# A later turn of the row maxima and a first pass that runs one step less ahead, in a two-pass attention kernel

### Which function is being tuned?

```python
h = _layernorm(x, axis=-1) * (1 + ca) + sa
q, k, v = proj(Wq, bq), proj(Wk, bk), proj(Wv, bv)      # (4, 16, 1024, 8)
scores = jnp.einsum('bhqd,bhkd->bhqk', q, k) * scale
attn = jax.nn.softmax(scores, axis=-1)
ctx = jnp.einsum('bhqk,bhkd->bhqd', attn, v)
x = x + ga * (ctx.transpose(0, 2, 1, 3).reshape(bs, seq_len, HIDDEN) @ Wo + bo)
...
x = x + gb * _L0_ffn_ref(_layernorm(x, axis=-1) * (1 + cb) + sb, ...)
```

### What was edited?

Two constants change. `LEAD` is how many steps of the first pass lie ahead of a period's own ten at its start. With it, period 0 does the steps 14 to 25 (12 of them) instead of 14 to 26 (13), period 6 does four instead of three, and the last step of the next pair falls in group 3 of a period instead of group 2. In period 0 that step is in group 4 both times, and group 6 has one step instead of two. `TURN_AT` is the slot before which the next pair's maxima are turned: 14 instead of 12, group 7 instead of 6. ScalarE's copy moves with it, and so does the number of the score bank that each tile uses.

```diff
-LEAD = 7
+LEAD = 6
 DEN_AT = 16
 UK = 4
 UNITS = KT // UK
 UNIT_SLOTS = 2 * UK + 2
 SLOTS = UNITS * UNIT_SLOTS
 
-TURN_AT = UNIT_SLOTS + 2
+TURN_AT = UNIT_SLOTS + 4
```

### What did one profiled run look like?

How to read it: one execution, slowest core, us unless ns; L and a number is a source line. 1 busy time by engine, 2 the same in 40 slices (tenths; PEclk the granted TensorE clock), 3 DMA queues, 4 the chain that set the end, 5 groups by cost and what they waited for, 6 DMA issues and landing times.

```text
span 308.9 us, 5766 instructions; the slowest of 8 cores (304.5 to 308.9 us)
## 1 busy us (share of the span) xinstructions
PE 260.1 (84%) x2197; PEld 124.7 (40%) x2197; DVE 223.3 (72%) x333; ACT 184.5 (60%) x367; POOL 48.0 (16%) x88
## 2 busy tenths in 40 slices
PE   8778868999999999898887778988897886978795
PEld 3441121122222222232342355765565555645554
DVE  4457997899999999210078888986889498486552
ACT  2273054689899899786354256575376566525462
POOL 2000001012111211182002311330202033030000
PEclk9797995899999999797999999999999999799999
DMA  6254300515144100000005010000200110010001
GB/s 149 81 199 147 96 31 1 187 64 146 31 122 124 52 9 18 2 7 0 5 2 138 1 37 0 2 1 2 63 9 0 38 34 2 0 37 3 0 2 38
DMA packets 13618, 14.52 MB, mean 47 GB/s; under 512 B 2915, under 2 KB 10609, under 8 KB 13585
## 3 DMA queue, kind: packets, MB, share of 16 engines
q1 hardware_dynamic: 12727, 13.88, 15.8%
q10 hardware_dynamic: 864, 0.27, 0.4%
HBM read 8.31 MB, written 2.85 MB: 36 GB/s over the span
## 4 chain that ended last, share of the span: by engine, by line
PE 39%; DVE 29%; ACT 16%; issue 9%; DMA 2%; POOL 2%; ACTq 1%; DVEq 0%; POOLq 0%
PE big L693 9%; DVE half_max L1442 8%; ACT probs L1163 7%; PE big L680 5%; PE big L637 3%; DVE unit L1531 3%; DVE top L1560 3%; DVE turned L1542 3%; PE big L845 2%; DMA bias<-in_biases 2%; DVE turned L1553 2%; PE big L816 2%; PE big L702 2%; PE big L977 2%; DVE norms L1510 2%
## 5 line engine op out<-in xcount | busy, mean ns | idle before, releaser
L1442 DVE TENSOR_REDUCE half_max<-big 128x2 f32<-128x1024 f32 x80 | 92.5, 1218 | 6.9 <-PE big L637 6.5
L1163 ACT ACTIVATE probs<-big 128x512 f32<-128x512 f32 (+1 forms) x160 | 78.5, 557 | 11.6 <-PE big L680 9.6
L680 PE MATMUL big<-q_stack,k_stack 51*128 51x512 bf16 (+1 forms) x256 | 48.2, 301 | 2.1 <-ACT probs L1163 2.1
L693 PE MATMUL big<-probs,v_slots 128*16 128x290 f32 x512 | 46.3, 440 | 3.5 <-ACT head_out L1178 2.6
L637 PE MATMUL big<-k_stack,q_stack 48*128 48x512 bf16 x160 | 43.1, 406 | 6.7 <-DVE half_max L1442 5.7
L383 POOL TENSOR_TENSOR turn_sin<-unit,table 128x512 f32<-128x512 f32 x19 | 24.7, 1318 | 106.3 <-DVE unit L1531 106.3
L680 PEld LDWEIGHTS big<-q_stack,k_stack 51*128 51x128 bf16 x256 | 14.3, 96 | 36.2 <-ACT probs L1163 28.5
L1510 DVE TENSOR_REDUCE norms<-squares 128x16 f32<-128x1024 f32 x10 | 12.2, 1217 | 13.8 <-ACT squares L1231 13.7
L816 PE MATMUL big<-wqkv,x_in 128*128 128x512 f32 x40 | 19.2, 602 | 2.7 <-DVE unit L1531 2.2
L693 PEld LDWEIGHTS big<-probs,v_slots 128*16 128x16 f32 x512 | 9.0, 95 | 28.6 <-issue 18.7
L1252 ACT ACTIVATE sim_probs<-sim_probs 128x1024 f32<-128x1024 f32 x10 | 10.6, 1058 | 16.1 <-DVE sim_probs L1566 16.0
(11 more groups left out here) (178 smaller groups left out, 412.8 us busy)
## 6 DMA issues: line engine op xcount, KB each, us to landing
v_mix<-v_aug SPq DMA_DIRECT2D x20, 130.0 KB, 2.3
wqkv<-in_L_ffn_wqkv SPq DMA_DIRECT2D x2, 768.0 KB
k_stack<-k_rows SPq DMA_DIRECT2D x14, 96.0 KB
q_stack<-q_rows SPq DMA_DIRECT2D x14, 60.0 KB
k_rows<-parts SPq DMA_DIRECT2D x2, 384.0 KB, 3.4
w<-in_L_ffn_w SPq DMA_DIRECT2D x1, 682.0 KB
rope<-in_rope SPq DMA_DIRECT2D x1, 640.0 KB
x_tok<-in_x SPq DMA_DIRECT2D x2, 256.0 KB, 5.1
```

Of the source, the lines that this page charges most:

```text
L680: mm = nc.tensor.matmul(ps_score[at % BANKS][:, cols], k_stack[rows, p, kt * P:(kt + 1) * P], q_stack[rows, p, own], start=True, stop=True)
L693: mm = nc.tensor.matmul(ps_out[at:at + VW, 0:HALF], v_slots[:, kt, 2 * p + a, :], probs[:, (UNITS * p + u) % RING, k, a, b * HALF:(b + 1) ...
L1163: nc.scalar.activation(dst, src, ACT.Exp, scale=ATT_SCALE).then_inc(bank_read, 1)
L1442: nc.vector.tensor_reduce(half_max[:, p % 2, half, :, q], ring[t % 2][:, :, :], AX.X, ALU.max).then_inc(ring_read, 1)
```

### How long did it take before?

| what | value |
|---|---|
| time, median of 3 runs | 309.05 us (308.95 to 311.7) |
| profiled execution, its own time | 310.71 us |
| its span on the slowest core | 308.9 us (cores 304.5 to 308.9) |
| TensorE matmul, busy | 260.1 us, 84% |
| VectorE, busy | 223.3 us, 72% |
| ScalarE, busy | 184.5 us, 60% |
| GpSimd, busy | 48.0 us, 16% |
| row maxima (L1442), 80 of 1218 ns | 92.5 us on VectorE |
| exponentials (L1163), 160 | 78.5 us on ScalarE |
| scores, second pass (L680) and first pass (L637) | 48.2 and 43.1 us on TensorE |
| values (L693) | 46.3 us on TensorE |

### What did the forecast say?

The prediction took TensorE to set the pace around period 0's turn, with both savings there on the path: 309.05 - 1.06 + 0.15 = 308.1 us, range 306.6 to 310.3 us.

### What happened to the run time?

About level: a run takes 0.35% less time than it did.

Over 20 runs of each, the kernel after took 310.34 us in the median (308.72 to 326.41) and the kernel before 311.32 us (308.95 to 327.64). The ratio of after to before is 0.9965, 95% interval 0.9949 to 0.9981 (the few runs in which one die was held at a lower clock are left out): 0.35% faster, 1.1 us of 311.3. The median of three runs that the prediction started from, 309.05 us, lies 2.3 us under the median of the 20.

What follows compares the result with a forecast made beforehand.

Steps and rivals of the forecast that it cites:

- Period 0 gives 1.06 us: Around period 0's turn: TensorE's 0.63 us wait for split maxima goes, and one first-pass step instead of two saves 0.43 us.
- A longer busy stretch around 50 us might bring the clock back earlier, some tenths more: TensorE around 50 us: a longer busy stretch might return the clock earlier, for some tenths of a us more.
- Periods 1 to 5 keep their pace: In periods 1 to 5 the work is the same in another order, so their pace was expected to stay.
- The step that returns in period 6 costs 0.15 us: The step taken from period 0 returns in period 6; its matmul pair can cost 0 to 0.4 us, taken as 0.15.
- The DMAs that place the maxima might be late by 0.5 us per period: Landing counted from the issue's end: 108.6 us, a 0.5 us stall in each of six periods, 3.2 us, giving 311.3 us.

### Why was the prediction right in its direction and size, and wrong in its level and reasons?

The change has two parts: the row maxima are turned two slots later (the late turn), and the first pass runs one step less ahead (the shorter lead). A period is the second pass over one pair of heads, 0 to 7. The prediction said 308.1 us from 309.05 us, a ratio of 0.9969, with a range of 306.6 to 310.3 us. Measured were a ratio of 0.9965 (0.9949 to 0.9981) and a median of 310.34 us, just above the range. What put the time outside it is the first term of the sum: 309.05 us was the median of three runs, and 20 runs of the same kernel gave 311.32 us, 2.3 us more.

**Main cause.** The kernel got 1.1 us faster because TensorE ran less at half clock. The new order of work by itself saved nothing and probably lost some 0.4 us. Two profiled executions of each kernel, 16 cores, show both. The order: period 0 gave 0.95 us (22.41 to 21.46 us, among cores on which its half clock lasted about 7 us in both kernels), the five steady periods cost 0.89 us, and the stretch from the middle of period 6 to that of period 7 cost 0.50 us (12.80 us after, against 12.30 us on the four cores of before that kept the full clock). That is a loss of 0.44 us. The clock: in period 0 it gave the other 0.41 us of 1.36 us, since half clock lasted about 10 us on 10 of 16 cores before and on 2 of 16 after. It gave 1.02 us in that same stretch (13.32 us, the mean of before with its drops, less 12.30) and 0.85 us in the stretch behind, and 0.60 us were lost behind the attention, which I count as clock too, since half clock lasted longer there: 1.68 us net. Before, 12 of 16 cores fell to half clock in period 6, and after the change none did. One pair of matmuls added to the kernel before in that period, whose result nobody reads, removed the drops on all eight cores and made the kernel 0.2% faster (ratio 0.998, 0.9965 to 0.9995) with every other period as it was.

The timed executions point the same way. On one chip, the mean clock over all cores was 0.9612 in 13 executions of before and 0.9672 in 7 of after, and the mean core's span fell by 0.78 us (the slowest core's by 1.11 us). A drop of 3.4 us lowers a core's mean clock by 0.0056 (0.5 x 3.4 / 306) and costs 1.3 to 1.4 us in periods 6 and 7, so I estimate the clock's part at 1.4 us and the order's at a loss of 0.6 us. The kernel with only the pair of matmuls added tests this way of counting: on another chip the mean clock rose from 0.9646 to 0.9678, worth some 0.8 us by the same estimate, and the mean core's span fell from 306.92 to 306.25 us. That is less than the 1.8 us by which its profiled cores were shorter over periods 6 and 7, so the drops fall on fewer cores in the timed executions than in the profiled ones.

**The size of the gain was met by luck.** The prediction had 0.91 us (1.06 less 0.15 us), nearly all from the order of work. The 1.1 us that came are another sum: a loss from the order and a larger gain from the clock.

**Period 0 gives 1.06 us** (0.63 us of TensorE's waiting for the maxima that GpSimd splits, and 0.43 us for a group with one first-pass step instead of two). Right in size: 0.95 us at equal clock, 1.36 us with it. The late turn alone gave 0.69 us at equal clock (21.72 against 22.41 us), close to the 0.63 us. The shorter lead alone gave 0.1 us (23.04 against 23.13 us, among cores with about 10 us of half clock), although its group was 0.43 us shorter in the trace; on top of the late turn it was worth about 0.3 us (21.72 to 21.46 us). The prediction held the two terms for independent, and that was not so: the turn's wait of 0.63 us for GpSimd stayed with the lead alone.

**A longer busy stretch around 50 us might bring the clock back earlier, some tenths more.** This came. Half clock in period 0 lasted about 10 us on 23 of 32 cores of the kernels without the late turn there and on 5 of 32 with it; from before to after this was worth about 0.4 us. The prediction did not put it into its sum.

**Periods 1 to 5 keep their pace.** This step failed. They went from 12.28 to 12.45 us each, 0.89 us in all. With the late turn alone they took 12.45 us and with the lead alone 12.36 us. The turn had stood where ScalarE waited for it behind its copy of the head output (0.40 us before the copy of the maxima). Two slots later ScalarE waits there all the same (0.69 us, for scores), and the turn's bank is missing for the next scores: the second tile of that group starts 0.38 us behind the first instead of 0.23 us. That the bank is the reason is read from the wait's releaser and the count of three banks; no kernel with a fourth score bank was run, as the kernel's tiles fill all eight PSUM banks.

**The step that returns in period 6 costs 0.15 us.** This failed too, with the sign. The pair of matmuls as such cost 0.03 us there (12.33 us against 12.30 us with the full clock), and it saved a clock drop worth 1.3 to 1.4 us on most cores. The prediction looked for a gain of the clock in period 0 only, though the trace before shows half clock from 128 to 131.4 us.

**The DMAs that place the maxima might be late by 0.5 us per period.** They were not: in period 3 they were issued at 104.99 to 106.58 us, and the next period's first scores at 108.51 us waited only for an exponential, 0.19 us as before.

**What is lost behind the attention.** Near 260 us, in the second block, both kernels have one more drop of the clock. It lasted 3.5 us in the slowest core of before and 6.8 us in that of after (granted clock 0.84 and 0.69 in the 11 us from 258 us; 0.16 x 11 / 0.5 and 0.31 x 11 / 0.5). The longer one stands on 3 of 16 cores of before and 14 of 16 of after, but also on 4 of 8 with the pair of matmuls added and on 1 of 8 with the lead alone. So it is no price of the full clock in period 6 as such; what sets it stays open. The Trainium skill, "TensorE: Matmul & The Clock Gate", Part 1 (The HAM clock gate), says that the throttled state is the default and activity releases it, and that where the transition falls varies from run to run. The traces agree: in period 0 of one and the same kernel the half clock ended after about 7 us on 6 of 16 cores and after about 10 us on the others.

**What stays open.** Why the drop in period 6 goes away is not shown. TensorE's pause ahead of it is 0.79 us in both kernels, and in those with the pair added or with the late turn alone. The added step or pair puts more matmuls ahead of it, but the late turn alone does not and removed the drop as well. With the lead alone the cores of the profiled execution were 1.0 us shorter than before in the mean, from the first exponentials on, yet the timed runs show no gain (ratio 1.0009, 0.9983 to 1.0034). On that chip the mean core's span was 306.92 us before and 306.84 us with the lead alone, at a mean clock of 0.9646 and 0.9672: by the estimate above some 0.6 us from the clock and nearly as much lost by the order. One profiled execution is a small sample of where drops fall.

### What carries over to other kernels?

Before moving a small operation out of a place where it waits, look at whether another engine waits at that place anyway, and whether the new place takes a buffer from a full ring: here 0.63 us saved once stood against 0.17 us in each later period. In a loop where TensorE pauses, read the granted clock just behind the pause on every core: a single pair of spare matmuls in front of it gained 0.2% here, where the reordering by itself gained nothing, so added work can make a kernel faster. A difference of 1 us in 310 us is to be forecast as a ratio, and a median of three runs is no level to start a range of 1% from. When the forecast gain and the measured one agree, still count the clock's part before crediting the order of work.

### What did the runs show of the hardware?

- A drop of TensorE's clock in periods 6 and 7 here lasts about 3.4 us and costs 1.3 to 1.4 us (13.6 to 13.7 against 12.3 us; 10.0 against 8.7 us in the stretch behind). Equal cores on equal instructions split into the two lengths with nothing between.
- Two matmuls of 48x128 by 48x512, issued some 2 us ahead of a pause of 0.79 us (at 122.43 us, the pause from 124.75 us, on one core), removed the drop behind it: 12 of 16 cores without them, none of 8 with them. Moving the turn two slots, with no matmul added ahead of the pause, removed it as well.
- The half clock in period 0 lasts about 7 or about 10 us and nothing between. With the late turn it was the shorter one on 27 of 32 cores, without it on 9 of 32.
- A later drop can take part of this back: near 260 us it lasted 6.8 us on 14 of 16 cores after and 3.5 us on 13 of 16 before.
